# Two graph attention layers on eight cores: the sum of all values from the sums of h, and another order of work between the layers

### What does this kernel compute?

```python
# x: 8 x 2048 x 256; four heads of 64
# layer 0
h = relu(layernorm(x))
q, k, v = h @ Wq.T + bq, h @ Wk.T + bk, h @ Wv.T + bv
scores = clip(q k^T / 8, -10, 10); scores = where(adj == 0, -10, scores)
# softmax within each chunk of 256 keys, the weighted values summed over the chunks
out = ctx @ Wo.T + bo + h
x = x + layernorm(out) * gamma + beta
# layer 1
h = relu(layernorm(x))
Wh = h @ W                                   # per head
e = leaky_relu(ei + ej); att = softmax(where(adj > 0, e, -9e15))
x = x + elu(att @ Wh)
```

### Which lines change?

The sum of all Wh is no longer made from Wh with a matrix of ones. VectorE sums h of layer 1 (turned, features on partitions) over the nodes of each block: blocks 0 and 1 within the loop (passes 4 and 6, step 5), block 2 and the halves of block 3 behind it; it adds these sums up, spreads the total over 128 columns in qT, and TensorE multiplies that by W in two products at the end. The last scaled sums of block 3 are added to the chunks on VectorE (`add_last`), so `last_y` has one product where it had two. On ScalarE the copies of block 2's projections alternate with the normalisations, and block 3's first normalisation stands ahead of block 2's last copy. The store of block 3's output of layer 0 is issued ahead of that of block 2's logits.

```diff
-def sum_values(pe, held, tiles):
-    for jt in tiles:
-        mm = pe.matmul(held.bank[:, 0:F], held.ones[:, :], held.hT[:, jt // TI, jt % TI * F:(jt % TI + 1) * F],
-                       start=(jt == 0), stop=(jt == NT - 1))
+def sum_values(pe, held, feature_sums, waug):
+    for kc in range(KC):
+        mm = pe.matmul(held.bank[:, 0:F], feature_sums[:, kc, 0:P], waug[:, kc, 0:F], start=(kc == 0), stop=(kc == KC - 1))
     return mm
...
+SUM_STEP = 5
...
+    feature_sums = qT
...
             store_x1(NI - 2)
+            store_x1(NI - 1)
             store_er(NI - 2)
...
-            store_x1(NI - 1)
...
         TensorE, behind the loop
-            for b in range(2):
-                pe.wait_ge(added, (NIT0 - 1) * ADDS + 3 + b)
-                last_y(chunks[:, b, :], b, 0)
-            pe.wait_ge(scaled, 2 * (NG0 - 1) + 1)
-            for b in range(2):
-                last_y(num_slot(NG0 - 1, b), b, 0, last=(b == 1))
-            for b in range(2):
-                last_y(chunks[:, b, :], b, 1)
+            for hv in range(2):
+                pe.wait_ge(late, hv + 1)
+                for b in range(2):
+                    last_y(chunks[:, b, :], b, hv, last=(b == 1))
             pe.wait_ge(*emptied(side_uses[-1]))
             turn_h2(n, 0, ps_p)
-            pe.wait_ge(scaled, 2 * NG0)
-            for b in range(2):
-                last_y(num_slot(NG0 - 1, b), b, 1, last=(b == 1))
             pe.wait_ge(num_saved, 2 * NG0)
             for t in (0, 1):
                 project_wh(n, t, ps_n[:, t, :])
-            pe.wait_ge(ones_set, 1)
+            turn_h2(n, 1, ps_p)
             pe.wait_ge(wh_saved, 2 * (TI * n + 2))
-            sum_values(pe, held, range(0, TI))
-            turn_h2(n, 1, ps_p)
-            sum_values(pe, held, range(TI, 2 * TI))
             for t in (2, 3):
                 project_wh(n, t, ps_n[:, t % 2, :])
-            pe.wait_ge(wh_saved, 2 * (NT - TI))
-            sum_values(pe, held, range(2 * TI, NT - TI - 2))
...
-            sum_values(pe, held, range(NT - TI - 2, NT - TI))
             turn_h2(n, 1, bank[1])
-            pe.wait_ge(wh_saved, 2 * (NT - 2))
-            sum_values(pe, held, range(NT - TI, NT - 2))
             for t in (2, 3):
                 project_wh(n, t, bank[t - 2])
+            pe.wait_ge(h_spread, KC)
+            sum_values(pe, held, feature_sums, waug).then_inc(values_summed, 1)
             pe.wait_ge(er_saved, n)
             turn_er(n, ps_p)
-            sum_values(pe, held, range(NT - 2, NT)).then_inc(values_summed, 1)
...
         VectorE
+            def add_last(hv):
+                w = slice(hv * 2 * P, (hv + 1) * 2 * P)
+                first = (2 * NG0 - 2) % NS
+                dve.wait_ge(scaled, 2 * (NG0 - 1) + hv + 1)
+                dve.wait_ge(added, (NIT0 - 1) * ADDS + 4)
+                dve.tensor_tensor(chunks[:, :, w], chunks[:, :, w], num[:, first:first + 2, w], ALU.add).then_inc(late, 1)
+            def sum_features(n, w, into):
+                dve.tensor_reduce(hsum[:, :, into], h2T(n)[:, :, w], AX.X, ALU.add).then_inc(h_summed, 1)
...
                     for m in masks_of(step):
                         mask(m)
+                    if it % 2 == 0 and it >= 4 and c == SUM_STEP:
+                        dve.wait_ge(turn_saved, it - 2)
+                        sum_features(it // 2 - 2, slice(0, IB), it // 2 - 2)
...
                 scale_last(hv)
+            for hv in range(2):
+                add_last(hv)
...
             statistics(1, n, 1)
+            dve.wait_ge(turn_saved, 2 * n)
+            sum_features(n - 1, slice(0, IB), n - 1)
+            for hv in range(2):
+                dve.wait_ge(turn_saved, 2 * n + hv + 1)
+                sum_features(n, slice(hv * 2 * P, (hv + 1) * 2 * P), n + hv)
+            dve.wait_ge(h_summed, NI + 1)
+            dve.tensor_reduce(htotal[:, :], hsum[:, :, :], AX.X, ALU.add).then_inc(h_total, 1)
+            dve.wait_ge(h_total, 1)
+            for kc in range(KC):
+                dve.tensor_scalar(feature_sums[:, kc, 0:P], held.ones[:, :], htotal[:, kc:kc + 1], None, ALU.mult).then_inc(h_spread, 1)
...
-            dve.wait_ge(values_summed, 1)
...
         ScalarE, behind the loop
             make_h2(n, 0)
             save_turn(n, 0, ps_p)
-            for t in (0, 1):
-                save_wh(n, t, ps_n[:, t, :])
+            save_wh(n, 0, ps_n[:, 0, :])
             make_h2(n, 1)
+            save_wh(n, 1, ps_n[:, 1, :])
             save_turn(n, 1, ps_p)
-            for t in (2, 3):
-                save_wh(n, t, ps_n[:, t % 2, :])
+            save_wh(n, 2, ps_n[:, 0, :])
+            make_h2(n + 1, 0)
+            save_wh(n, 3, ps_n[:, 1, :])
+            save_turn(n + 1, 0, bank[0])
+            save_er(n, ps_p)
             n = NI - 1
-            make_h2(n, 0)
-            save_turn(n, 0, bank[0])
-            save_er(n - 1, ps_p)
             make_h2(n, 1)
```

More of the change, by code:

```diff
@@ L136, in stage_layer0 @@
     hnorm = s.sb("hnorm", [P, 2, NT])
+    hsum, htotal = s.sb("hsum", [P, KC, NI + 1]), s.sb("htotal", [P, KC])
     st, mv = s.sb("st", [P, NT, 6]), s.sb("mv", [P, NT, 2])
@@ L201, in stage_layer0 @@
     wa_made, wa_product, xin_in, hb_relu, hb_made, xb_made = sems("wa", "wap", "xin", "hbr", "hb", "xb")
+    h_summed, h_total, h_spread = sems("hsum", "htot", "hspread")
     y_proj, y_made, normed, gained, x1_made, x1_out = sems("yp", "y", "norm", "gain", "x1m", "x1o")
```

### Where does the old version spend its time?

How to read it: one execution, slowest core, us unless ns; L and a number is a source line. 1 busy time by engine, 2 the same in 40 slices (tenths; PEclk the granted TensorE clock), 3 DMA queues, 4 the chain that set the end, 5 groups by cost and what they waited for, 6 DMA issues and landing times. The chain is left out here.

```text
span 599.9 us, 11630 instructions; the slowest of 8 cores (595.3 to 599.9 us)
## 1 busy us (share of the span) xinstructions
PE 558.3 (93%) x4594; PEld 223.6 (37%) x4594; DVE 489.2 (82%) x629; ACT 286.4 (48%) x546; POOL 290.8 (48%) x194
## 2 busy tenths in 40 slices
PE   3999999999999889997989997997999999999995
PEld 2563333333343324443333433674222333333331
DVE  4547898999977898777798676564999999999974
ACT  2434556655655757654666655446951261201202
POOL 1203387886988698686798786630000400400401
PEclk9999999999999999999999998999999999999998
DMA  8621322224220123210132001813800020030001
GB/s 216 165 75 35 107 71 76 59 71 123 72 66 24 37 86 109 68 39 20 36 126 69 1 1 28 140 37 95 137 1 1 3 61 11 2 69 3 19 19 36
DMA packets 37878, 36.18 MB, mean 60 GB/s; under 512 B 19504, under 2 KB 27568, under 8 KB 37824
## 3 DMA queue, kind: packets, MB, share of 16 engines
q1 hardware_dynamic: 37824, 35.43, 22.7%
HBM read 29.36 MB, written 4.23 MB: 56 GB/s over the span
## 5 line engine op out<-in xcount | busy, mean ns | idle before, releaser
L1082 POOL TENSOR_TENSOR pair_sum<-ex 128x1024 f32<-128x1024 f32 x62 | 146.6, 2377 | 90.6 <-DVE m L680 49.1
L700 DVE SCALAR_TENSOR_TENSOR ex<-ps_s,mask_log 128x1024 f32<-128x1024 f32 x128 | 154.7, 1210 | 40.3 <-PE ps_s L460 37.1
L924 ACT ACTIVATE ex<-ex 128x1024 f32<-128x1024 f32 x128 | 135.3, 1057 | 109.0 <-DVE ex L700 108.7
L460 PE MATMUL ps_s<-qT,kT 64*128 64x512 f32 x512 | 130.4, 624 | 2.3 <-DVE ex L700 1.8
L1324 PE MATMUL ps_n<-pr,hT 128*32 128x512 f32 x1024 | 122.6, 597 | 1.2 <-DVE pr L1401 1.2
L475 PE MATMUL ps_n<-ex,vt 128*32 128x512 f32 x1024 | 123.2, 599 | 0.5 <-ACT num L932 0.5
L1401 DVE SCALAR_TENSOR_TENSOR pr<-rho,tau,m 128x2048 f32<-128x2048 f32 x48 | 112.3, 2394 | 0.0
L1563 POOL TENSOR_TENSOR fill<-whall,einv 128x512 f32<-128x512 f32 x8 | 20.4, 2564 | 157.7 <-DVE einv L1420 157.7
L460 PEld LDWEIGHTS ps_s<-qT,kT 64*128 64x128 f32 x512 | 43.9, 187 | 65.3 <-issue 52.1
L1335 PE MATMUL ps_d<-pr,vrep 128*32 128x512 f32 x480 | 61.6, 592 | 0.0
L475 PEld LDWEIGHTS ps_n<-ex,vt 128*32 128x32 f32 x1024 | 26.8, 109 | 87.5 <-issue 71.7
(11 more groups left out here) (157 smaller groups left out, 551.9 us busy)
## 6 DMA issues: line engine op xcount, KB each, us to landing
adjt<-in_adjT SPq DMA_DIRECT2D x32, 512.0 KB, 4.0
kT<-s_er SPq DMA_DIRECT2D x1, 2048.0 KB, 16.8
xo<-s_x SPq DMA_DIRECT2D x4, 512.0 KB, 10.7
out<-eb SPq DMA_DIRECT2D x8, 256.0 KB, 2.6
ctx<-chunks SPq DMA_DIRECT2D x14, 128.0 KB, 2.3
ex<-in_x SPq DMA_DIRECT2D x3, 512.0 KB, 9.2
xin<-in_x SPq DMA_DIRECT2D x3, 512.0 KB, 5.5
s_x<-y SPq DMA_DIRECT2D x3, 512.0 KB, 3.8
```

Of the source, the lines that this page charges most:

```text
L460: mm = pe.matmul(ps_s[:, t, h, :], kT[half(h), it % 2, jt * P:(jt + 1) * P], qT[half(h), it % 2, :], start=True, stop=True)
L700: dve.scalar_tensor_tensor(out=ex[:, g % EXS, t, :, :], in0=ps_s[:, t, :, :], scalar=-LIM / SPAN, in1=mask_log[:, it // KC % 2, c * TPC + ...
L924: nc.scalar.activation(e, e, ACT.Exp, scale=SPAN).then_inc(probs, 1)
L1082: nc.gpsimd.tensor_tensor(pair_sum[:, u % PSS], ex[:, 2 * G % EXS, k], ex[:, (2 * G + 1) % EXS, k], ALU.add).then_inc(summed, 1)
```

### How long did it take before?

| | |
|---|---|
| time, median of 3 runs | 602.43 us (600.94, 602.43, 622.49) |
| the profiled execution | 601.64 us, span of its slowest core 599.9 us |
| TensorE busy | 558.3 us (93%), 4594 products |
| VectorE busy | 489.2 us (82%) |
| ScalarE busy | 286.4 us (48%) |
| GpSimd busy | 290.8 us (48%) |
| granted clock of TensorE, mean by core | 0.991 to 0.994 |

### Faster or slower?

Change in run time: -0.46%.

| | before | after |
|---|---|---|
| median of 6 runs | 601.67 us | 598.36 us (597.98 to 599.18) |
| ratio to before | | 0.9954, 95% interval 0.9935 to 0.9974 |
| profiled execution: time, span of the slowest core | 601.64, 599.9 us | 598.01, 596.2 us |
| spans of the 8 cores | 595.3 to 599.9 us | 593.9 to 596.2 us |
| TensorE busy | 558.3 us | 552.0 us |

The forecast of 598.6 us (596.2 to 601.6) holds the time. A measured ratio of 0.9954 is a gain of about 3 us, small but clear of the noise.

What follows compares the result with a forecast made beforehand. Between the layers in-order TensorE holds all behind a wait, and the last projected tile sets the end. The sum -4.05 + 1.0, about -3.0 us, takes about 601.7 us to 598.6 us, between 596.2 and 601.6.

Steps and rivals of the forecast that it cites:

- The size of the removal: Between the layers: three groups of the ones product ahead of the last tile's work go, 1.89, 1.13 and 1.03 us, together -4.05 us.
- The additions: Two additions on VectorE between the layers: third block's first normalisation about 1.5 us later, partly covered by TensorE, charged +1.0 us.
- The clock: Strongest way to slower: lower TensorE clock from the projections into layer two, three pairs costing 6 us against 3 won, 604.5 us.
- The second layer only shifts: Second layer, from 418 us on: TensorE runs without a gap, so it only shifts with the work before it.
- The loop: Two added reductions in the loop, about 1.1 us each, fall where VectorE idled 2.78 us waiting for TensorE: nothing.

### Why was the prediction right in its time, and where its steps missed?

**The main cause.** TensorE works in order, and between the layers products with a matrix of ones, whose result nobody needed yet, stood ahead of turnings and projections on the chain. The time from the last turning of the denominators to the maximum of the logits fell from 28.81 to 25.30 us on the slowest core when the sum was made from the sums of h instead and ScalarE's order was turned round to use the room. It takes both. With the ones products put back and everything else of the change kept, that time was 29.5 us on the one core that kept its clock and up to 32.1 us on the others, and the kernel took 605.13 us, more than the 601.67 us before: without the removal there is no gain. With the sum from h alone the kernel took 601.26 us, no less than before. With the sum and ScalarE's order, but without the additions on VectorE, it had the ratio of the whole change, 0.9954.

**The size of the removal, forecast -4.05 us: right in its total, which is in part luck.** With the sum from h and ScalarE's new order, but without the additions on VectorE, the stretch was 24.72 us at full clock: 28.81 - 24.72 = 4.09 us. The forecast was read off three groups of ones products, of 1.89, 1.13 and 1.03 us, each ahead of one piece of work. But two more groups stood ahead of the last projections, of 1.97 us at 396.05 us and of 1.03 us at 408.12 us, and were left out; all five are 7.05 us. They did not come back one for one, because TensorE now waits for ScalarE at those places instead, 0.3 to 0.8 us each time. From each pair of projections to the next that kernel became 2.40, 0.81 and 0.89 us shorter, where 1.89, 1.13 and 1.03 us were forecast. With the sum from h alone the stretch was 26.38 us on the cores that kept their clock, so the sum brings 2.43 us of it. ScalarE's order brings the other 1.66 us: 0.75 us where the third block's second normalisation starts ahead of a copy, and 0.89 us where the last block's first one does.

**The additions, forecast +1.0 us: wrong.** They were expected to delay the third block's first normalisation by 1.5 us and the chain by 1.0. The normalisation did come 1.48 us later (8.05 us behind the turning of the denominators, before 6.57), but the projection behind it did not: 10.68 us, before 10.79. Before, the projection stood behind the second half of the output product, which ended 10.95 us behind the turning (at 393.65 us); with half the products it ended at 8.01 us (390.01 us). So the delay went into time that TensorE had spent on products. The step that failed is the charge for the part of the delay that TensorE was not thought to cover (two thirds of it, though it was said to be covered for the most part): the halved product freed 2.94 us there, more than the whole delay. The rate was off as well: the row of 1.01 us that priced an addition ran beside GpSimd; the two took 1.29 us together. The Trainium skill (VectorE: DVE Perf Modes, "The TRN2 errata") gives 691 ns for a 128x512 fp32 addition; the two in 1.29 us, overlapping in the records, and the single 0.68 us of the residual addition agree. With idle turnings of a matrix put into TensorE's gaps, so that the clock stayed up, the stretch is 24.55 us with the additions, and it is 24.72 us without them: the delay costs the chain nothing. What the additions with the halved product do cost came by the clock: as the change ran, 25.30 us against 24.72.

**The clock, forecast as a rival that turns the gain into a loss: half right, and left out of the sum.** TensorE's granted clock did fall to the lower level (1.2 GHz, half of 2.4) among the projections, as the rival had it: 0.76 over 390 to 397 us, where before it was 1.00, after TensorE had stood idle about 1.3 us for the normalisation and had little to do on either side of it. The projections took 3.16 us, before 1.94. With 38 idle turnings in the gaps the clock stayed at 1.00 there and the stretch came to 24.55 us, so the clock costs 25.30 - 24.55 = 0.75 us. It fell again at 411 to 418 us, to 0.55: on six of the eight cores the first four weighted masks of layer 1 then took 4.4 to 4.9 us, where 3.3 us is the time at full clock. Together some 2 us on such a core, not the 6 us of three pairs of projections (by which 598.6 us becomes 604.6, where 604.5 was written): only one pair was hit, and on core 0 the kernel before had paid 0.9 us of its own later on. The Trainium skill (TensorE: Matmul & The Clock Gate, "What's actually happening") describes two states, half and full clock, set by how busy TensorE has been recently; the projections agree, 1.94 us at one and up to 3.70 us at the other.

The two falls go with two different parts of the change. The one at the first projections goes with the halved output product: with the ones products back it was still there on seven of eight cores (2.98 to 3.69 us), and with the output product of before it was on none (1.94 us), whether ScalarE's order was the old or the new one. The one at the start of layer 1 goes with the missing ones products: with them put back the first product of layer 1 took 1.12 us on all eight cores, as before; without them it took 1.69 to 2.07 us on all eight with the old output product and ScalarE's new order, and 2.07 us on three of eight with ScalarE's old order too.

**"The second layer only shifts": wrong by that.** It was taken to run without a gap from 418 us on, though TensorE was busy for 6.42 of the 7.00 us behind that point and VectorE for all of them. Its start lost 1.43 us on the slowest core, and the rest gave back 0.91.

**The loop, forecast zero: right.** 334.28 us, before 334.31; of the two added reductions of 1.21 us one lies where VectorE had waited 2.78 us for TensorE, the other where it had waited 1.58 us.

So 598.6 us was met at 598.36 us partly by luck. On the slowest core 1.0 us was charged for additions whose delay cost nothing, and nothing for the clock, which took 0.75 us between the layers and, net of what the kernel before had paid, 0.52 us in layer 1. These two misses nearly cancel. A further 0.70 us of that core's 3.7 us lies ahead of the last turning, 0.67 us of it ahead of the first scores, where the two programs are the same; nothing shows that it belongs to the change.

### What carries over to other kernels?

A product that nobody waits for still costs time if it stands in an in-order engine ahead of work that the chain needs; and to use the room, the other engines' order has to change with it: the sum alone gave 2.4 of the 4.1 us. Count what products that go did for the clock: in the changed kernel TensorE's granted clock fell among the first projections on all eight cores and at the start of layer 1 on six, and as the slowest of eight cores sets the time, one core that loses it is enough; the kernel with the sum from h alone came out at 601.26 us, no faster than before, although five of its cores gained 2.4 us between the layers. Two forecast terms that cancel look like one that is right: check the stretches, not only the end.

### What did the runs show of the hardware that was not expected?

The same program on eight cores keeps or loses the clock core by core: with the sum from h alone, five cores projected each pair in 1.94 to 2.05 us in one execution, and the other three took 3.5 to 3.7 us for one or two of the pairs; in other executions other cores had the lowest mean clock and the longest spans. The Trainium skill (TensorE: Matmul & The Clock Gate, "What's actually happening") says that the moment at which the activity is judged doesn't start with the kernel and that the point of change varies; cores that differ under one program fit that, though no run here shows it as the reason.

Idle turnings between the projections moved the loss and did not end it: with them the clock held to 411 us and was 0.76 over the next seven microseconds, and five of eight cores took 1.1 us more for the rest of layer 1.
